# Expert layers of a mixture of experts, interleaved across tiles on TensorE

**Profiler page.** How to read it: one execution, slowest core, us unless ns; L and a number is a source line. 1 busy time by engine, 2 the same in 40 slices (tenths; PEclk the granted TensorE clock), 3 DMA queues, 4 the chain that set the end, 5 groups by cost and what they waited for, 6 DMA issues and landing times. The chain is left out here.

```text
span 1177.5 us, 23286 instructions
## 1 busy us (share of the span) xinstructions
PE 1079.2 (92%) x8070; PEld 1018.1 (86%) x8070; DVE 917.7 (78%) x2228; ACT 615.8 (52%) x1218; POOL 243.6 (21%) x264
## 2 busy tenths in 40 slices
PE   8999999999999999996499999999999999999958
PEld 7899999999999999986488888888888888888948
DVE  6887877777777766666388888888888888888658
ACT  3444444343444434442277766677766677766424
POOL 1011101111111110112113222233222233222270
PEclk9999999999999999998699999999999999999979
DMA  3211111111111100016655556555565555556556
GB/s 95 81 55 55 60 50 41 51 55 45 40 39 37 41 28 28 28 41 151 171 188 195 192 218 222 189 190 190 200 223 216 189 186 195 193 217 221 164 200 229
DMA packets 81282, 153.32 MB, mean 130 GB/s; under 512 B 13884, under 2 KB 58046, under 8 KB 76224
## 3 DMA queue, kind: packets, MB, share of 16 engines
q1 hardware_dynamic: 74400, 135.65, 34.4%
q0 software_dynamic: 6816, 16.83, 4.0%
HBM read 123.81 MB, written 30.45 MB: 131 GB/s over the span
## 5 line engine op out<-in xcount | busy, mean ns | idle before, releaser
L1069 ACT ACTIVATE mid<-ps_h,b1s 128x256 f32<-128x256 f32 x312 | 127.4, 492 | 166.0 <-PE ps_h L41 166.0
L1034 POOL DMA_INDIRECT expert_rows<-esb,eidx x78 | 76.5, 980 | 395.5 <-DVE esb L1186 373.7
L520 ACT ACTIVATE scores<-scores,negm 128x512 f32<-128x512 f32 (+2 forms) x144 | 98.8, 687 | 79.8 <-DVE negm L794 79.8
L788 DVE CUSTOM_DVE_ANT_0 scores<-ps_s,causal 128x512 f32<-128x512 f32 (+2 forms) x144 | 92.9, 645 | 37.9 <-PE ps_s L41 27.1
L473 POOL DMA_INDIRECT routed_rows<-trow,slot x64 | 63.0, 984 | 239.8 <-DVE slot L872 211.8
L1174 DVE TENSOR_TENSOR midTl<-mid,midTh 128x512 fp32r<-128x512 f32 x156 | 108.0, 692 | 5.4
L1152 DVE TENSOR_TENSOR w10l<-scores,w10h 128x1024 fp32r<-128x1024 f32 x40 | 80.9, 2025 | 31.5 <-ACT w10h L1049 31.5
L39 PE MATMUL ps_h<-xrTh,w10h 128*128 128x256 f32 x320 | 92.6, 289 | 13.6 <-ACT mid L1069 12.2
L39 PE MATMUL ps_e<-w20h,midTh 128*128 128x256 f32 x320 | 93.9, 294 | 9.4 <-DVE midTl L1174 9.4
L39 PE MATMUL ps_h<-xrTh,w11h 128*128 128x256 f32 x304 | 88.0, 289 | 12.0 <-ACT mid L1069 12.0
L39 PE MATMUL ps_e<-w21h,midTh 128*128 128x256 f32 x304 | 89.5, 294 | 9.2 <-DVE midTl L1174 9.2
(11 more groups left out here) (236 smaller groups left out, 3748.1 us busy)
## 6 DMA issues: line engine op xcount, KB each, us to landing
scores<-in_L_ffn_W_dram SPq DMA_DIRECT2D x40, 1024.0 KB, 6.8
w1r<-in_L_ffn_W_dram SPq DMA_DIRECT2D x19, 1024.0 KB, 5.1
w2r<-in_L_ffn_W_dram SPq DMA_DIRECT2D x19, 1024.0 KB, 7.1
xr<-routed_rows SPq DMA_DIRECT2D x39, 257.0 KB, 2.8
yt<-expert_rows SPq DMA_DIRECT2D x16, 512.0 KB, 6.0
b2s<-in_L_ffn_b_dram SPq DMA_DIRECT2D x39, 128.0 KB, 3.0
xn<-in_L_attn_x_dram SPq DMA_DIRECT2D x16, 256.0 KB, 2.9
xres<-in_L_attn_x_dram SPq DMA_DIRECT2D x32, 128.0 KB, 2.7
```

The costliest lines, as they stand in the source:

```text
L520: nc.scalar.activation(p, p, ACT.Exp, bias=negm[:, i:i + 1], scale=SCALE, accum_out=lsum[:, i, c:c + 1]).then_inc(exp_done, 1)
L788: dve.tensor_tensor_reduce(scores[:, g % NS, 0:w], ps_s[g % 2][:, 0:w], mask, 1.0, NEG, ALU.add, ALU.max, mxs[:, i, c:c + 1]).then_inc(sco ...
L1034: pool.indirect_dma_start(yk, bass.IndirectOffsetOnAxis(ap=eidx[p][:, s:s + 1], axis=0), esb[p][:, s, :], None, bounds_check=K2 * S - 1, o ...
L1069: r = nc.scalar.activation(mid[:, h, :], ps_h[q % 2][:, k * TS:(k + 1) * TS], ACT.Relu, bias=b1s[p][:, h:h + 1])
```

**Timings so far.**

| what | value |
|---|---|
| span of the profiled execution | 1177.5 us |
| busy over the span: PE, DVE, ACT, POOL | 92%, 78%, 52%, 21% |
| window 900 to 1100 us (expert stage): PE, DVE, ACT busy | 183.10, 174.52, 139.16 us |
| granted TensorE clock in that window | 1.00 |
| relu `mid` (L1069), one of 128x256 | 492 ns |
| rounding `midTh` (L1172) and subtraction `midTl` (L1174) | 435 and 692 ns |
| split of the first weight, 1024 columns: ACT (L1049), DVE (L1152) | 2063 and 2025 ns |
| row subtraction `xrTl` (L1165) | 684 ns |

**Computes.**

```python
x = x + attention(layernorm(x), Qw, Kw, Vw)            # x: 4096 rows of 256, causal
t = layernorm(x) @ W_in + b_in
probs = softmax(t @ W_gate + b_gate)                   # 8 experts
topv, topi = top_k(probs, 2); topv = topv / topv.sum()
route = zeros_like(probs).at[rows, topi].set(topv)
mid  = relu(einsum('nd,edh->neh', t, W1) + b1)         # W1: 8 x 256 x 1024
eout = einsum('neh,ehd->ned', mid, W2) + b2            # W2: 8 x 1024 x 256
out  = x + einsum('ne,ned->nd', route, eout) @ W_out + b_out
```

**Modification.** TensorE's order becomes: hidden step q of tile t, then an output step that lies two steps back, so the last two output steps of tile t-1 stand in tile t. The add into `esb` (`leave`) moves with them: VectorE does it for tile t-1 in tile t, after the third hidden step's rounding. The first weight is no longer permuted when it is split, which needs the first bias in columns (a transpose in the attention stage, `bT`, writes `b1_columns`). The second weight is loaded in rows of 1 KB instead of 8 KB per partition, and split in two halves instead of four quarters. The transposed rows get two buffers. SyncE loads the biases on semaphores of their own, later in its order. The order of GpSimd (`store`) is not changed.

```diff
 # SyncE, load(t, p)
                     if not head:
                         done = sp.snap(t - 1)
...
                         sp.wait_ge(xt_full, done)
                         sp.wait_ge(idx_done, done)
                     sp.dma_start(xr[p][:], xs[bass.ds(r, TS), :].rearrange("(a q) d -> q a d", q=P))\
...
                     sp.dma_start(w1r[p], W1[bass.ds(e, 1), :, :].rearrange("a (c q) n -> q (a c) n", q=P))\
...
-                    sp.dma_start(w2r[p], W2[bass.ds(e, 1), :, :].rearrange("a (q c) n -> q (a c) n", c=HC))\
+                    sp.dma_start(w2r[p], W2[bass.ds(e, 1), :, :].rearrange("a (c q) n -> q (a c) n", q=P))\
...
+                    if biases:
+                        sp.wait_ge(relu_done, relus)
+                        load_b1(e1, 1 - p)
+                        sp.wait_ge(e_out, outs)
+                        load_b2(e2, p)
 # ScalarE
-                    nc.scalar.copy(w1[p][0][:, c].rearrange("q h m -> q m h"),
-                                   w1r[p][:, c, :].rearrange("q (m h) -> q m h", h=HC)).then_inc(w1_hi, 1)
+                    nc.scalar.copy(w1[p][0][:, c, :], w1r[p][:, c, :]).then_inc(w1_hi, 1)
...
                 def tile(t, p, last):
...
+                    relu(t, p, 0)
                     if not last:
-                        rows_hi(t + 1)
-                        for q in range(HQ):
-                            split_w2(t + 1, 1 - p, q)
+                        split_w1(t + 1, 1 - p, 0)
+                    relu(t, p, 1)
+                    if not last:
+                        split_w1(t + 1, 1 - p, 1)
+                        rows_hi(t + 1, 1 - p)
+                    relu(t, p, 2)
+                    if not last:
+                        split_w2(t + 1, 1 - p, 0)
+                    relu(t, p, 3)
+                    if not last:
+                        split_w2(t + 1, 1 - p, 1)
 # TensorE
                 def tile(t, p, first, head, last_tile):
+
                     for q in range(HQ):
...
+                        hidden(t, p, q, first)
+                        if q >= 2:
+                            back(t, p, q - 2, head or first)
+                        elif not first:
+                            back(t - 1, 1 - p, q + 2, False)
+                        if q == 1 and not last_tile:
+                            rows(t + 1, 1 - p, False)
 # VectorE
+                def tile(t, p, first, head, last):
+                    halves(t, 0)
+                    if not last:
+                        split_w1(t + 1, 1 - p, 0)
+                    halves(t, 1)
+                    if not last:
+                        split_w1(t + 1, 1 - p, 1)
+                        rows_lo(t + 1, 1 - p)
+                    halves(t, 2)
+                    if not first:
+                        leave(t - 1, 1 - p, head)
+                    if not last:
+                        split_w2(t + 1, 1 - p, 0)
+                    halves(t, 3)
+                    if not last:
+                        split_w2(t + 1, 1 - p, 1)
```

More of the change, by code:

```diff
@@ L93, in ffn_group @@
         return out
-    late = [("Wi", 0), ("wT", 2), ("G", 0)]
+    late = [("Wi", 0), ("wT", 2), ("G", 0), ("bT", 0)]
     next_b, last_pv, finished = 0, None, []
@@ L177, in build_kernel @@
     x2d = nc.dram_tensor("x_after_attention", [S, D], F32).ap()
+    b1d = nc.dram_tensor("b1_columns", [E, P, HC], F32).ap()
     plan = make_plan(NT)
@@ L182, in build_kernel @@
         chunk0.append(chunk0[-1] + i // 4 + 1)
-    KINDS = ("wT", "M", "G", "xT", "qm", "v", "fT", "t", "pre")
+    KINDS = ("wT", "M", "G", "bT", "xT", "qm", "v", "fT", "t", "pre")
     HILO = ("M", "xT", "qm", "v", "fT")
@@ L268, in build_kernel @@
             pad = sb("pad", [P, ROW], F32)
+            b1_rows = sb("b1_rows", [P, P], F32)
+            b1_cols = sb("b1_cols", [P, E * HC], F32)
             causal = sb("causal", [P, CH], F32)
@@ L356, in build_kernel @@
             padded = sem("padded")
+            b1_in = sem("b1_in")
+            b1_stored = sem("b1_stored")
             block = ctx.enter_context(nc.Block())
@@ L378, in _ @@
                 load_x(1)
+                sp.wait_ge(consts, 9)
+                sp.dma_start(b1_rows[0:E * HC, :], b1.rearrange("e (c q) -> (e c) q", q=P)).then_inc(b1_in, 16)
                 for it in plan:
@@ L396, in _ @@
                         sp.dma_start(w1r0, W1[0].rearrange("(c p) n -> p c n", p=P)).then_inc(in_w1[0], 16)
+                    elif it[0] == "bT":
+                        sp.wait_ge(misc_done, job[it] + 1)
+                        sp.dma_start(b1d.rearrange("e q c -> q e c"),
+                                     b1_cols[:].rearrange("q (e c) -> q e c", e=E)).then_inc(b1_stored, 16)
                     elif it == ("place", NH - 1, 0):
@@ L419, in _ @@
                 sp.wait_ge(pt_full, chunk0[NT])
-                sp.dma_start(w2r0, W2[0].rearrange("(p c) n -> p c n", c=HC)).then_inc(in_w2[0], 16)
+                sp.dma_start(w2r0, W2[0].rearrange("(c p) n -> p c n", p=P)).then_inc(in_w2[0], 16)
                 for p in range(2):
@@ L423, in _ @@
                 sp.wait_ge(padded, 16 * (E + 1))
+                sp.wait_ge(b1_stored, 16)
             @block.gpsimd
@@ L452, in _ @@
                 pool.iota(tau_i[:], pattern=[[1, NTILES]], base=0, channel_multiplier=0).then_inc(consts, 1)
+                pool.memset(b1_rows[:], 0.0)
                 link(pool.memset(pad[:], 0.0))
@@ L588, in _ @@
                         last.then_inc(misc_full, 1)
+                    elif kind == "bT":
+                        pe.wait_ge(b1_in, 16)
+                        ps = bank(it)
+                        pe.transpose(ps[:, 0:P], b1_rows[:], ident[:]).then_inc(misc_full, 1)
                     elif kind in ("xT", "fT"):
@@ L748, in _ @@
                         dve.wait_ge(misc_done, job[it] + 1)
+                    elif kind == "bT":
+                        dve.wait_ge(misc_full, job[it] + 1)
+                        dve.tensor_copy(b1_cols[:], ps_m[job[it] % 2][:, 0:E * HC]).then_inc(misc_done, 1)
                     elif kind == "ln1":
@@ L928, in build_kernel @@
             ps_x = ctx.enter_context(nc.psum_tensor("ps_x", [P, CH], F32))
-            NHB = 3
+            NHB = 2
             ps_h = [ctx.enter_context(nc.psum_tensor(f"ps_h{k}", [P, CH], F32)) for k in range(NHB)]
@@ L938, in build_kernel @@
             b2s = [sb(f"b2s{p}", [P, D], F32) for p in range(2)]
-            w1 = [[sb(f"w1{p}{k}", [P, DC, HC, P], F32R) for k in "hl"] for p in range(2)]
+            w1 = [[sb(f"w1{p}{k}", [P, DC, F], F32R) for k in "hl"] for p in range(2)]
             w2 = [[sb(f"w2{p}{k}", [P, HC, D], F32R) for k in "hl"] for p in range(2)]
-            xrT = [sb(f"xrT{k}", [P, DC, TS], F32R) for k in "hl"]
+            xrT = [[sb(f"xrT{p}{k}", [P, DC, TS], F32R) for k in "hl"] for p in range(2)]
             mid = sb("mid", [P, HC, TS], F32)
@@ L949, in build_kernel @@
             in_x = [sem(f"in_x{p}") for p in range(2)]
-            in_b = [sem(f"in_b{p}") for p in range(2)]
+            in_b1 = [sem(f"in_b1{p}") for p in range(2)]
+            in_b2 = [sem(f"in_b2{p}") for p in range(2)]
             xt_full = sem("xt_full")
@@ L961, in build_kernel @@
             mid_lo = sem("mid_lo")
-            h1_done = sem("h1_done")
             e_full = sem("e_full")
@@ L983, in _, with expert_of, load_b1, load_b2 @@
             def _(sp):
-                def load(t, p, head):
+                def expert_of(t):
+                    return sp.snap(sp.value_load(tile_expert[0:1, bass.ds(t, 1)], min_val=0, max_val=E - 1))
+                def load_b1(e, p):
+                    sp.dma_start(b1s[p][:], b1d[bass.ds(e, 1), :, :].rearrange("a q c -> q (a c)"))\
+                      .then_inc(in_b1[p], 16)
+                def load_b2(e, p):
+                    sp.dma_start(b2s[p][:], b2[bass.ds(e, 1), :].partition_broadcast(P).rearrange(
+                        "q a n -> q (a n)")).then_inc(in_b2[p], 16)
+                def load(t, p, head, biases):
                     r = sp.snap(sp.value_load(tile_row[0:1, bass.ds(t, 1)], min_val=0, max_val=E * REGION))
-                    e = sp.snap(sp.value_load(tile_expert[0:1, bass.ds(t, 1)], min_val=0, max_val=E - 1))
+                    e = expert_of(t)
+                    if biases:
+                        e1, e2 = expert_of(t - 1), expert_of(t - 2)
                     if not head:
@@ L989, in load @@
                         q1 = sp.snap(DC * (t - 1))
-                        q2 = sp.snap(HQ * (t - 1))
+                        q2 = sp.snap(2 * (t - 1))
+                        if biases:
+                            relus = sp.snap(HQ * (t - 2))
+                            outs = sp.snap(t - 3)
                         sp.wait_ge(xt_full, done)
@@ L1007, in load @@
-                    sp.dma_start(b2s[p][:], b2[bass.ds(e, 1), :].partition_broadcast(P).rearrange(
-                        "q a n -> q (a n)")).then_inc(in_b[p], 16)
```

(155 more changed lines are left out.)

**Outcome.** Change in run time: +24.4%.

The changed kernel takes 1461.43 us (median of 5 runs, 1458.5 to 1468.94) against 1175.27 us (5 runs) of the kernel before: a ratio of 1.244, 95% interval 1.2409 to 1.2472. The forecast direction is right. The forecast size is not: +286 us came, +149 us had been forecast, and the range ended at 1370.

A forecast was written before the change was run, and what follows sets the result against it. A once-per-tile loop from add to add was to bound the kernel: 5.7 us to the weight's issue, 5.1 landing, about 7 of work, some 17.8 us per tile. 4.2 us more over about 36 closings gave +151 us: 1324 us, range 1280 to 1370.

The forecast's parts named there:

- The forecast direction: Whole kernel: slower by over 0.2%, chance 0.93; within 0.2% 0.01; faster by over 0.2% 0.06.
- The forecast size: Whole kernel: about 36 closings at 4.2 us more per tile, +151 us, to 1324 us, range 1280 to 1370.
- The loop: Expert loop: add of t-2 gates the first weight's load, load gates splits, splits gate add of t-1; some 17.8 us per tile.
- the load in the ring: SyncE's first weight of the next tile: lands 5.1 us after its issue and then gates the splits.
- The work after the load: ScalarE split, then VectorE's two splits, two rounding steps, row subtraction and add: together about 7 us.
- The estimates for contiguous splits: First weight's splits: 1.1 us on ScalarE (twice 0.57) and 1.2 us each on VectorE (twice 0.62).
- The way from the add to the weight's issue: From an add's end, over the stores and GpSimd's index cast, to the first weight's issue: 5.7 us.
- The clock: TensorE idles for a third of each tile, and a lower granted clock could add a little; no size given.
- The other side: Load issued early enough, TensorE's 12.4 us per tile sets the pace: about 1130 us; faster by over 0.2% had 0.06.
- the most to be had: TensorE in the expert loop, busy 183.10 of 200 us: at most about 1.15 us per tile to gain.

**Why the direction was right and the size wrong.**

**Main cause.** The kernel became slower because the change closed a ring of waits once per tile. The output add of a tile was moved on VectorE behind work that depends on SyncE's next loads; those loads wait for an index conversion on GpSimd, and GpSimd converts that index only after storing the output of the previous add. What the loads end with is the first bias, 4 KB, which the tile's first relu needs and which is queued behind both weights of the next tile. One turn takes 21.66 us on average, where a tile took 13.59 us: 36 turns x 8.07 us = 290 us, which is the difference of the two profiled spans; the medians differ by 286. Opening the ring at one point, with GpSimd converting the index one tile ahead and nothing else changed, gave 1122.16 us, below the 1175 us of the kernel before.

**The loop was right.** The prediction said that the add's new place closes a loop once per tile, from the add over the store, the index and the next load back to the next add. The trace shows each of these links, and putting the add first in VectorE's tile gave 1236.0 us from 1461.43.

**The step that failed: the load in the ring.** The prediction counted 5.1 us from the issue of the first weight to its landing and took that weight for the last thing the ring waits for. But the change also moved the first bias: that of a tile is now queued behind both weights of the next tile, and the tile's very first relu needs it. From the weight's issue to the relu it took 8.22 us in the turn that was read, 3.1 more, or 112 us over 36 turns. The diff shows the bias's place, and the prediction's sum has no term for it. The bias's own wait, for earlier relus, did not hold it up: the one wait in that queue was for the index. A load's own wait is not all: it inherits every wait that stands ahead of it in its queue, and the transfer time of what stands there. With the bias queued ahead of those waits the kernel took 1324.49 us, and a turn 17.44 us on average, where 1324 us and 17.8 us had been forecast. There ScalarE waits for the first weight, as the prediction had it, and one turn is 5.28 + 5.10 + 6.83 us, against 5.7 + 5.1 + 7 in the forecast. That the medians meet to half a us is luck, as its runs spread from 1315.94 to 1332.65.

**The work after the load: nearly right.** About 7 us of splits, roundings and add were forecast from the landing of the weight; 7.69 us were measured from the first relu. That stretch has the relu and its rounding in it besides, and no split on ScalarE, since the ring enters at the relu and not at the split. The estimates for contiguous splits held: 1.05 us on ScalarE and 1.22 us on VectorE for 1024 columns, against 1.1 and 1.2. The way from the add to the weight's issue was 5.26 us, with 5.7 forecast.

**The average turn.** The turn that was read is 21.16 us and the average 21.66, which makes 36 x 0.5 = 18 us; some turns take 23 us, with the bias landing in 9.0 in place of 7.0 us in one of them. The prediction had no term for this scatter. Together the differences (3.1 for the load, 0.7 for the work, 0.5 for the scatter, less 0.4 on the way to the issue) are 3.9 us per turn and about 140 us over 36 turns; the forecast was 137 us short.

**The clock: no cost was seen.** The prediction thought that a lower granted clock might add a little. The granted clock in the stage did fall, from 1.00 to 0.81. After an idle stretch of 6.28 us TensorE's matmuls of 256 columns come 0.21 us apart, for 2.7 us, then 0.12 us apart again, which are the levels of 1.2 and 2.4 GHz. With the gap filled by idle multiplications the clock was 0.96 and the kernel took 1483.35 us, no less than 1461.43. TensorE's pace is not a link of the ring: from the first relu to the add VectorE works without a wait.

**The other side was sized well.** The prediction's rival was that the load is issued early enough, so that TensorE's 12.4 us per tile set the pace and the time is about 1130 us. With the ring opened it was 1122.16 us, at 12.0 us per tile with TensorE never idle. The 12.4 us were TensorE's busy time in the old stage, where it still stopped for other engines; where the 0.4 us went was not followed up. So the gain per tile with the ring opened is 1.6 us, more than the 1.15 us that the prediction took for the most to be had.

**Small rows: a minor part.** The second weight in 8 KB rows, which pairs its rows with other hidden units and so computes another output, took 1445.1 us: 16 us less. The bias behind it landed 0.6 us earlier. The Trainium skill, page "DMA: Bandwidth & Descriptors", section "Specifications", puts the least transfer for full rate at 512 B. The trace agrees with it in the main: a weight of 1 MB landed in 7.5 us in rows of 1 KB and in 7.0 us in rows of 8 KB.

**What to carry to other kernels.**

When an in-order stage is moved back by part of a tile, walk every in-order queue once round: from the moved step to what it releases, to the queues behind that, and back to what the moved step now waits behind. If the walk returns within one tile, its full length is the least time per tile, however idle the engines are. In that walk count a small load with everything that stands ahead of it in its queue, and look for the cheapest place to open the ring, here one 2-column conversion issued a tile earlier.

**What the runs showed of the hardware that was not expected.**

A transfer of 4 KB took 1.6 us from issue to landing when both weights had been issued some 7 us earlier (kernel before) and 7.3 us when it was issued right behind their 2 MB on the same queue (kernel after). The bias in the kernel before (KB, median us to landing):

```profile
b1s<-in_L_ffn_b_dram SPq DMA_DIRECT2D x15, 4.0 KB, 1.6
```

The Trainium skill, page "DMA: Bandwidth & Descriptors", section "Queues, rings and completion order", says that each DMA engine takes the descriptors of a ring in order, and that the signal of completion lands only after all earlier writes of that engine. The two landings agree with it.

GpSimd's conversion of two columns had a median of 1.73 us in the kernel before, 0.22 us in the kernel after and 0.66 us with the ring opened. In the kernel before, in the tile that was read, it ran beside a VectorE subtraction of two inputs (GpSimd from 862.63 for 1.72 us, VectorE from 862.32 for 2.01 us); in the kernel after VectorE was idle then (GpSimd from 1021.59, VectorE idle from 1020.76 to 1031.78). The two go together in these traces; no run separated them.
